# Graph attention: the key projection of a head pair in one 1024-wide job instead of two of 512

## The edit

The two key jobs of a head pair become one that fills the slot's 1024 columns, with the same matmuls in the same order. It stands in rounds 6, 22 and 38 (and ahead of round 0); rounds 4, 14 and 30 have no key job left. Each of the two evacuations is one 1024-wide instruction in place of two 512-wide ones.

```diff
--- before.py
+++ after.py
@@ -57,7 +57,7 @@
 
 def attention_order():
 
-    order = [("q", 0), ("q", 1), ("k", 0), ("k", 1)]
+    order = [("q", 0), ("q", 1), ("k", 0)]
     for n in range(0, UNITS + LAG + 4, 2):
         m = n - LAG
         if 0 <= m < UNITS:
@@ -68,12 +68,8 @@
             order.append(("rsum_bc", m // 16 - 1))
         if n % 8 == 2 and 8 <= n < UNITS - 8:
             order.append(("q", n // 8 + 1))
-        if n == 4:
-            order.append(("k", 2))
         if n % 16 == 6 and n < UNITS - 16:
-            order.append(("k", 2 * (n // 16) + 3))
-        if n % 16 == 14 and n < UNITS - 32:
-            order.append(("k", 2 * (n // 16) + 4))
+            order.append(("k", n // 16 + 1))
         if m >= 16 and m % 16 == 0:
             order.append(("rsum", m // 16 - 1))
         if m >= 4 and m % 4 == 0:
@@ -469,7 +465,7 @@
             "wout": ("mixM", 0), "ffn": ("v1", 3), "k1": ("k1", 3), "v1": ("v1", 3), "q1": ("q1", 3),
             "wout1": ("mixout1", 3)}
         for l in range(L):
-            LAST_USE.update({f"gv{l}": (f"gv{l}", 3), f"gq{l}": (f"q{l}g", H - 1), f"gk{l}": (f"k{l}g", H - 1),
+            LAST_USE.update({f"gv{l}": (f"gv{l}", 3), f"gq{l}": (f"q{l}g", H - 1), f"gk{l}": (f"k{l}g", 3),
                              f"go{l}": (f"wo{l}", 3), f"w12{l}": (f"f{l}", 3)})
 
         block = ctx.enter_context(nc.Block())
@@ -874,13 +870,12 @@
                         done(act, f"q{l}g", n)
                         nc.scalar.activation(QS[:, n % 2, 0, :], QF[:], ACT.Copy).then_inc(q_rounded, 1)
                     elif step == "k":
-                        pair, hs = n // 2, slice(n % 2 * D, (n % 2 + 1) * D)
-                        if pair >= 2:
-                            act.wait_ge(psum_full, INDEX[(f"score{l}g", 16 * pair - 17)] + 1)
-                        elif pair == 1:
+                        if n >= 2:
+                            act.wait_ge(psum_full, INDEX[(f"score{l}g", 16 * n - 17)] + 1)
+                        elif n == 1:
                             act.wait_ge(*pt_free)
                         src = full(act, f"k{l}g", n)
-                        nc.scalar.activation(KS[pair % 2][:, 0, hs], src[:, 0:D], ACT.Copy).then_inc(k_rounded, 1)
+                        nc.scalar.activation(KS[n % 2][:, 0, :], src, ACT.Copy).then_inc(k_rounded, 1)
                     elif step == "score" and n >= 1:
                         exp_until(n - 1)
                     elif step == "turn":
@@ -1363,9 +1358,8 @@
                                                 ALU.add, ALU.mult).then_inc(dve_evacuated, 1)
                     elif step == "k":
                         src = full(dve, f"k{l}g", n)
-                        dve.wait_ge(k_rounded, H * l + n + 1)
-                        own, hs = KS[n // 2 % 2], slice(n % 2 * D, (n % 2 + 1) * D)
-                        nc.vector.tensor_tensor(own[:, 1, hs], src[:, 0:D], own[:, 0, hs].bitcast(fp32),
+                        dve.wait_ge(k_rounded, H // 2 * l + n + 1)
+                        nc.vector.tensor_tensor(KS[n % 2][:, 1, :], src, KS[n % 2][:, 0, :].bitcast(fp32),
                                                 ALU.subtract).then_inc(dve_evacuated, 1)
                     elif step == "score":
                         src = full(dve, f"score{l}g", n)
@@ -1917,7 +1911,7 @@
                 b = n // 8
                 wait(q_rounded, H * l + b + 1)
                 wait(q_split, H * l + b + 1)
-                need(f"k{l}g", 2 * pair, 2 * pair + 1)
+                need(f"k{l}g", pair)
                 slots = [slot_of(f"score{l}g", n + e) for e in range(2)]
                 for hf in range(2):
                     hs = slice(hf * D, (hf + 1) * D)
@@ -1956,12 +1950,8 @@
                     elif step == "k":
                         if n == 0:
                             w_ready(pe, f"gk{l}")
-                        pair, hf = n // 2, n % 2
                         w = wtile(f"gk{l}")
-                        for k in range(FC):
-                            last = mm(slot[:, 0:D], w[:, k, pair * P:(pair + 1) * P], XT[:, k, hf * D:(hf + 1) * D],
-                                      k == 0, k == FC - 1)
-                        end(last)
+                        end(halves(slot, lambda k: w[:, k, n * P:(n + 1) * P], lambda k: XT[:, k, :], FC))
                     elif step == "score":
                         if n % 2 == 1:
                             both_heads(l, n - 1)
```

## The computation

```python
# x: 1024 x 512, layer l of 2, 8 heads of 64
q = (x @ Wq[l].T + bq[l]).reshape(N, 8, 64) / sqrt(64)
k = (x @ Wk[l].T).reshape(N, 8, 64)
v = (x @ Wv[l].T).reshape(N, 8, 64)
# over the edges src -> dst, kept as a dense 1024 x 1024 matrix (MASK) in the kernel
p = softmax over the edges of each dst of (q[dst] . k[src])
x = batchnorm(x + (sum of p * v[src]) @ Wo[l].T + bo[l])
x = batchnorm(x + relu(x @ W1[l].T + b1[l]) @ W2[l].T + b2[l])
```

## Where the time went without the edit

| what | value |
|---|---|
| median of 3 runs | 1154.54 us (1152.68 to 1156.78) |
| the profiled execution's time, span | 1156.78 us, 1154.8 us |
| PE (TensorE) busy | 1067.5 us, 92% |
| DVE (VectorE) busy | 630.3 us, 55% |
| ACT (ScalarE) busy | 424.0 us, 37% |
| POOL (GpSimd) busy | 174.6 us, 15% |
| chain that ended last | PE 84%, DVE 8%, ACT 3% |

### Profiler output for the unedited kernel

How to read it: one execution, slowest core, us unless ns; L and a number is a source line. 1 busy time by engine, 2 the same in 40 slices (tenths; PEclk the granted TensorE clock), 3 DMA queues, 4 the chain that set the end, 5 groups by cost and what they waited for, 6 DMA issues and landing times.

```text
span 1154.8 us, 14917 instructions
## 1 busy us (share of the span) xinstructions
PE 1067.5 (92%) x5634; PEld 693.6 (60%) x5642; DVE 630.3 (55%) x1171; ACT 424.0 (37%) x594; POOL 174.6 (15%) x114
## 2 busy tenths in 40 slices
PE   6999999899778999989999999999899999999935
PEld 2725446688666888756666666434566666664423
DVE  4685676346585236155656664442455555653495
ACT  2501112454234213045555654111455555550134
POOL 2000000899053232000000000000000000004000
PEclk9999999989989999999999999999999999999977
DMA  9101100002000300100000010010100000100002
GB/s 320 37 0 37 36 9 11 1 1 70 4 0 1 109 8 30 51 23 1 1 1 1 1 74 1 2 37 35 37 1 1 1 1 1 37 1 20 1 1 73
DMA packets 17660, 31.09 MB, mean 27 GB/s; under 512 B 3708, under 2 KB 4924, under 8 KB 17342
## 3 DMA queue, kind: packets, MB, share of 16 engines
q1 hardware_dynamic: 14270, 28.08, 7.1%
q10 hardware_dynamic: 3328, 2.15, 0.6%
HBM read 28.12 MB, written 2.10 MB: 26 GB/s over the span
## 4 chain that ended last, share of the span: by engine, by line
PE 84%; DVE 8%; ACT 3%; issue 2%; POOL 2%; DMA 1%; DVEq 0%; SPq 0%; POOLq 0%; ACTq 0%
PE slots L1572 72%; PE slots L1639 13%; DMA W<-in_wkT 1%; POOL KR L593 1%; POOL MASK L594 1%; DVE PT L1378 1%; DVE rstd L1227 0%; DVE SM L1439 0%; DVE P0L L1192 0%; DVE X L1456 0%; DVE st L965 0%; DVE st L1423 0%; ACT P0R L784 0%; DVE SM L1240 0%; DVE PT L1522 0%
## 5 line engine op out<-in xcount | busy, mean ns | idle before, releaser
L1572 PE MATMUL slots<-XT,W 128*128 128x512 f32 x320 | 144.6, 601 | 0.0
L1572 PE MATMUL slots<-PT,XN 128*64 128x256 f32 x1024 | 117.6, 382 | 0.0
L991 DVE COPY PT<-slots 128x1024 f32<-128x1024 f32 (+1 forms) x65 | 78.9, 1213 | 70.8 <-PE slots L1639 69.8
L1572 PE MATMUL slots<-KS,QS 64*128 64x512 f32 x768 | 105.5, 407 | 7.7 <-DVE KS L1368 3.1
L1572 PEld LDWEIGHTS slots<-XT,W 128*128 128x128 f32 x320 | 58.6, 190 | 72.5 <-issue 70.8
L649 POOL TENSOR_TENSOR QS<-QF,QS 128x512 fp32r<-128x512 f32 x16 | 20.6, 1285 | 536.8 <-PE slots L1639 347.1
L1572 PE MATMUL slots<-PT 128*128 128x512 bf16 (+3 forms) x448 | 96.1, 347 | 2.2 <-ACT PT L680 1.2
L1572 PEld LDWEIGHTS slots<-PT,XN 128*64 128x64 f32 x1024 | 70.7, 137 | 42.9 <-issue 9.8
L680 ACT ACTIVATE PT<-slots 128x1024 f32<-128x1024 f32 x68 | 69.7, 1025 | 70.0 <-PE slots L1639 63.5
L1378 DVE CUSTOM_DVE_ANT_0 PT<-slots,MASK 128x1024 f32<-128x1024 f32 x64 | 75.8, 1222 | 31.9 <-PE slots L1572 31.9
L1378 DVE CUSTOM_DVE_ANT_0 SM<-slots,MASK 128x1024 f32<-128x1024 f32 x64 | 75.8, 1222 | 30.1 <-PE slots L1572 30.1
(11 more groups left out here) (349 smaller groups left out, 1660.0 us busy)
## 6 DMA issues: line engine op xcount, KB each, us to landing
X<-in_x SPq DMA_DIRECT2D x4, 512.0 KB, 11.1
W<-in_wout SPq DMA_DIRECT2D x2, 1024.0 KB, 5.2
W<-in_gv SPq DMA_DIRECT2D x2, 1024.0 KB, 8.6
W<-in_gq SPq DMA_DIRECT2D x2, 1024.0 KB, 5.0
W<-in_gk SPq DMA_DIRECT2D x2, 1024.0 KB, 5.3
W<-in_go SPq DMA_DIRECT2D x2, 1024.0 KB, 6.7
W<-in_w SPq DMA_DIRECT2D x2, 1024.0 KB, 4.8
out<-X ACTq DMA_DIRECT2D x1, 1600.0 KB, 6.0
```

The source lines that it names most:

```text
L991: nc.vector.tensor_copy(dst, src).then_inc(dve_evacuated, 1)
L1572: return nc.tensor.matmul(o_, lhsT, rhs, start=start, stop=stop)
```

## Timing with the edit

Slower: a run takes 0.91% more time than it did.

| | before | after |
|---|---|---|
| median, these runs | 1153.75 us (4 runs) | 1164.72 us (4 runs, 1163.74 to 1165.54) |
| ratio, 95% interval | | 1.0091 (1.0068 to 1.0112) |
| profiled execution, span | 1156.78, 1154.8 us | 1162.89, 1161.2 us |
| last key matmul ahead of round 0 to end of last `agg`, layer 1 | 498.67 to 712.67: 214.0 us | 493.02 to 713.71: 220.7 us |
| the same, layer 2 | 821.50 to 1035.75: 214.3 us | 822.53 to 1042.08: 219.6 us |

What follows compares the result with a forecast made beforehand. TensorE, busy 9 tenths or more nearly throughout the two attention layers, was taken as the bound; added waits of 1.9, 5.2 and 3.7 us sum to 10.8 on 1154.5. Predicted 1165.0 us, range 1160.0 to 1169.0.

Steps and rivals of the forecast that it cites:

- three terms: TensorE's added waits in the attention layers: layer starts 1.9 us, six key jobs inside layers 5.2, six bare rounds 3.7.
- That TensorE bounds the stretch and its work stays: Two attention layers: TensorE busy 9 tenths or more nearly throughout, same matmuls after the change; VectorE and ScalarE near half.
- The longer chain at each layer's start: Last key matmul to first score: 1024-wide copy and subtraction take 0.95 us more, in full at each start, 1.9 in all.
- The wait at the six key jobs inside the layers: Scores after a key job, released by transposes before, start 0.87 us late behind the subtraction; six times, 5.2 us.
- The bare rounds: Rounds 4, 14, 30 of each layer lose their key job; TensorE idles 0.61 us until VectorE empties slots; six times, 3.7 us.
- The way to the other side: In-stream waits do not come about, only the starts' 1.9 us remain: 1156.4 us, no change; within 0.3% given 0.08.

## Review

### Why the prediction was right

**The main cause.** TensorE has no slack in the two attention layers, and the change made it wait 12 times more for PSUM slots and keys, with no work taken from it. Its waits for the key subtraction rose from 3.1 to 9.9 us and its waits for emptied score slots from 2.6 to 6.3 us: 10.5 us, where the medians rose by 11.0 (1153.75 to 1164.72 us, ratio 1.0091, interval 1.0068 to 1.0112). The forecast, 1165.0 us from a sum of 10.8, was right in its three terms and in their causes. That it came within 0.3 us is in part luck: the interval leaves 7.8 to 12.9 us for the change, the sum had no term for the clock, and the sum on its own base of 1154.5 makes 1165.3, while the base came out at 1153.75.

**That TensorE bounds the stretch and its work stays** was right: the same 768 score matmuls and 320 matmuls of 512 columns on XT stand in both profiles, and each of three variants of the changed kernel with fewer waits had a lower median than it, by 7.0, 3.1 and 2.3 us. Only the 7.0 is clear of the noise; for the other two the traces below decide.

**The longer chain at each layer's start, 0.95 us twice: right in size, with one thing missing.** The first scores wait for the keys' copy and then their subtraction. The copy and the subtraction took 1.03 and 1.23 us in place of 0.60 and 0.69. From the last key matmul to the first score it went from 1.55 us (498.67 to 500.22) to 2.52 (493.02 to 495.54), 0.97 more; the waits for keys there went from 3.1 to 5.0 us in the two layers. What the sum did not have is the clock after this longer idle time: in the profiled execution it fell in the first layer, and the first scores took 2.75 us in place of 1.67, 1.1 us more.

**The wait at the six key jobs inside the layers, 0.87 us each, 5.2 in all: right.** The forecast was that the scores after such a job, released by the transposes before, would now be held by the longer evacuation. TensorE's idle time there was 0.81 us in the one looked at, and the waits for the key subtraction beyond those at the two starts sum to 4.9 us for the six. The cause is the rotation of four slots: the fourth job after a key job, the second score of the next round, takes its slot over, and only 1.75 us of transposes stand between. With the wide matmul job kept, and its first half evacuated while the second was computed, the kernel took 1157.69 us, and the waits for keys were back at 3.2 us: the late start and the length of the evacuation are what costs, not the wide matmul job. With the evacuation in halves but both behind the job the waits were 7.2 us and the time 1162.44.

**The bare rounds, 0.61 us each, 3.7 in all: right.** A round whose scores are followed at once by the next transposes gives VectorE 1.9 us to empty two slots, which takes it 2.4. Both ends were tested. Putting the two narrow key jobs of a pair together in the later round, with nothing made wider, added exactly these six waits (2.6 to 6.3 us) and took 1156.80 us against 1154.04. Leaving half of the columns of these rounds' scores out of the evacuation and the exponential in the changed kernel took the waits back to 2.6 us, at 1161.62 us.

**The way to the other side**, that the wide evacuations stay hidden and only the starts cost (1156.4 us), did not come about: they outlast the transposes at all six key jobs.

**How the parts add.** Before, 1154.0 us. With the bare rounds alone 1156.8. With the wide evacuations as well 1164.7. The first step is 2.8 us by the medians (interval 1.0 to 4.5) and 3.7 by the waits, the second 7.9 by the medians, which come from two sets of runs, and 6.8 by the waits, plus what the clock took. The medians of 4 to 10 runs do not settle the last microsecond of either. The traces do better, as they leave out the rest of the kernel; from the last key matmul ahead of the first scores to the end of the last aggregation, one profiled execution each:

| kernel | layer 1 | layer 2 | both, over before | its waits for keys and score slots, over before |
|---|---|---|---|---|
| before | 214.00 us | 214.25 us | | |
| narrow key jobs together in the later round | 215.97 | 216.12 | 3.8 | 3.7 |
| wide job, first half evacuated early | 215.98 | 215.97 | 3.7 | 3.8 |
| wide job, evacuated by halves after its end | 218.22 | 218.22 | 8.2 | 7.8 |
| wide job, short evacuation in the bare rounds | 218.72 | 218.76 | 9.2 | 6.8 |
| the changed kernel | 220.69 | 219.55 | 12.0 | 10.5 |

Where the clock stayed up, length and waits agree within 0.4 us. In the last two rows it was lowered at two layer starts and at one, which took 2.5 and 1.1 us; of the changed kernel's 12.0 us some 0.4 then stay without a cause.

The Trainium skill, "Perfetto Trace Analysis", section "Matmuls", advises to rotate independent matmul groups through different PSUM banks, so that the evacuation of one overlaps the matmuls of the next. The traces here agree with it, and show the bound of it: with four slots in turn the overlap lasts only as long as the jobs between, here 1.75 to 1.90 us of transposes against evacuations of 2.4 to 2.5 us.

### What to carry to other kernels

When slots rotate in a fixed list of jobs, a small job between two large ones is also the time in which a slower engine empties the slots; before merging two such jobs, look in the trace for a round that already lacks one and read its wait. A merged job's evacuation begins only at the end of all its work: count what follows its last matmul, one serial pass per engine, against the work that stands ahead of the next user of its slot. If the merged form is wanted for other reasons, let each half tell its end by itself; here that gave back 7.0 of the 11.0 us.

### What the runs showed of the hardware that was not expected

After the longer idle time at the first layer's start, while TensorE waited for the keys, TensorE's granted clock fell. The changed kernel, first layer and then second (stretch, length, busy time and count of each engine, granted clock):

```profile
493.00:495.50 2.50, 0.00 (x1) 0.00 (x0) 1.23 (x1) 1.02 (x1) 0.00 (x0) 1.00 0.00 0
495.50:498.50 3.00, 2.96 (x14) 2.72 (x16) 0.18 (x1) 0.00 (x0) 0.00 (x0) 0.54 0.00 0
```

```profile
822.00:825.00 3.00, 0.52 (x2) 0.00 (x0) 1.23 (x1) 2.31 (x2) 0.00 (x0) 1.00 0.00 0
825.00:827.00 2.00, 1.95 (x17) 1.81 (x19) 0.28 (x1) 0.00 (x0) 0.00 (x0) 1.00 0.00 0
```

The granted clock was 0.54 on average in the three microseconds behind an idle time of 2.5 us, nearly all of them at the lower of the two levels, 1.2 GHz, and the first scores took 2.75 us in the chain of waits; in the second layer, behind an idle time of the same length, it stayed at 1.00, and they took 1.68. In the run of the changed kernel with half of the score evacuation left out in six units, whose layer starts have the same idle time, it fell in both layers, and they took 2.94 us each:

```profile
499.00:502.00 3.00, 3.00 (x14) 2.60 (x16) 0.07 (x1) 0.00 (x0) 0.00 (x0) 0.50 0.00 0
```

Behind the shorter idle times at these starts, 2.26 us with the wide job evacuated by halves after its end, and 1.6 us in the kernel before, with the narrow jobs together and with the first half evacuated early, it stayed at 1.00 in the profiled executions. So it fell behind three of four idle times of 2.5 us and behind none of eight shorter ones; that the idle time is the cause was not tested, and why the fourth was spared is open. By the Trainium skill, "TensorE: Matmul & The Clock Gate", section "What's actually happening", the gate has two states, 1.2 and 2.4 GHz, set by how busy TensorE has been. The traces agree on the two levels, 1.00 and 0.50. What the lowered clock adds to the median of the changed kernel was not measured by itself, since the timed executions have no trace: in the profiled one it is 2.75 - 1.67 = 1.1 us. The mean granted clock of the timed executions lies between 0.970 and 0.979 in the kernel before (23 executions, 1159.02 us at 0.970 and 1151.83 at 0.979) and between 0.973 and 0.978 in the changed one, so much of the spread from run to run goes with the clock, whatever the kernel.
